# Attention: row-maxima units in two pairs of PSUM banks, turned scores in one pair, one semaphore per weight load

**Trace summary.** One profiled execution on the slowest core, in us unless ns is written; L12 is line 12 of the kernel. 1 busy time (PEld: TensorE's weight loads), 2 busy tenths in 40 slices (PEclk: granted clock), 3 DMA queues, 4 the chain that ended last, 5 costly groups with the idle time before them and its releaser, 6 DMA issues. The chain is left out here.

```text
span 2502.3 us, 33261 instructions
## 1 busy us (share of the span) xinstructions
PE 2365.6 (95%) x12542; PEld 1814.6 (73%) x12542; DVE 1656.7 (66%) x2124; ACT 1307.3 (52%) x1903; POOL 1333.4 (53%) x878
## 2 busy tenths in 40 slices
PE   7998899999999999999999999999899987878886
PEld 6876688888888888888888888888678764444434
DVE  6555887687588588588678678678465535555524
ACT  3314576477477467467567567657433223233554
POOL 2221498599499489589579669769622211000000
PEclk9999999999999999999999999999899998978999
DMA  5421333323233223333323323323134302000001
GB/s 136 97 74 53 110 114 103 92 94 120 78 110 118 79 96 113 90 104 111 89 95 109 101 93 111 97 92 102 55 77 105 95 14 79 1 2 2 2 2 48
DMA packets 163407, 204.09 MB, mean 82 GB/s; under 512 B 24396, under 2 KB 86224, under 8 KB 163120
## 3 DMA queue, kind: packets, MB, share of 16 engines
q1 hardware_dynamic: 163248, 201.96, 26.4%
HBM read 198.43 MB, written 3.15 MB: 81 GB/s over the span
## 5 line engine op out<-in xcount | busy, mean ns | idle before, releaser
L1930 POOL TENSOR_TENSOR mamba_w_lo<-mamba_raw,mamba_w_hi 128x512 fp32r<-128x512 f32 x272 | 436.2, 1613 | 289.0 <-ACT mamba_w_hi L1758 289.0
L76 PE MATMUL psum<-mamba_hT_lo,mamba_w_hi 128*128 128x512 f32 x1152 | 461.8, 401 | 5.6 <-DVE mamba_bc L2021 3.1
L77 PE MATMUL psum<-mamba_hT_hi,mamba_w_hi 128*128 128x512 f32 x1152 | 456.1, 396 | 0.0
L78 PE MATMUL psum<-mamba_hT_hi,mamba_w_lo 128*128 128x512 f32 x1152 | 456.1, 396 | 0.0
L1949 POOL TENSOR_SCALAR mamba_L<-mamba_A,mamba_ts 128x256 f32<-128x256 f32 (+1 forms) x256 | 334.3, 1320 | 0.1
L2053 DVE TENSOR_TENSOR mamba_L<-mamba_L,mamba_cb 128x1536 f32<-128x1536 f32 x128 | 302.0, 2359 | 22.2 <-ACT mamba_L L1807 16.4
L76 PEld LDWEIGHTS psum<-mamba_hT_lo,mamba_w_hi 128*128 128x128 f32 x1152 | 216.8, 188 | 55.8 <-DVE mamba_bc L2021 3.3
L2021 DVE SCALAR_TENSOR_TENSOR mamba_hid<-psum,mamba_cw,mamba_hid 128x1022 f32<-128x1022 f32 (+2 forms) x192 | 245.1, 1277 | 18.0 <-ACT mamba_hid L1765 13.5
L78 PEld LDWEIGHTS psum<-mamba_hT_hi,mamba_w_lo 128*128 128x128 f32 x1152 | 216.8, 188 | 52.4
L77 PEld LDWEIGHTS psum<-mamba_hT_hi,mamba_w_hi 128*128 128x128 f32 x1152 | 217.1, 188 | 49.2
L2080 DVE SCALAR_TENSOR_TENSOR mamba_zs_lo<-mamba_z,mamba_dgn,mamba_zs_hi 128x512 fp32r<-128x512 f32 x128 | 117.6, 923 | 171.9 <-ACT mamba_zs_hi L1830 171.9
(11 more groups left out here) (282 smaller groups left out, 4946.0 us busy)
## 6 DMA issues: line engine op xcount, KB each, us to landing
mamba_A<-mamba_a_dram SPq DMA_DIRECT2D x128, 512.0 KB, 4.4
mamba_raw<-in_win SPq DMA_DIRECT2D x144, 256.0 KB, 2.6
mamba_raw<-in_wout SPq DMA_DIRECT2D x128, 256.0 KB, 2.6
mamba_Eb<-mamba_e_dram SPq DMA_DIRECT2D x128, 128.0 KB, 3.0
ffn_raw<-in_w SPq DMA_DIRECT2D x80, 128.0 KB, 3.6
ffn_scl<-in_s SPq DMA_DIRECT2D x80, 128.0 KB, 3.7
ffn_scl<-in_s SPq DMA_DIRECT2D x86, 64.0 KB, 2.4
ffn_raw<-in_w SPq DMA_DIRECT2D x20, 256.0 KB, 2.6
```

What stands on the lines that cost most here:

```text
L76: e.matmul(out, wh, ml, start=start, stop=False)
L77: e.matmul(out, wh, mh, start=False, stop=False)
L78: return e.matmul(out, wl, mh, start=False, stop=stop)
L1930: e.tensor_tensor(w.lo[:, k % NSPLIT, :], raw[:, k % NRAW, :], w.hi_read[:, k % NSPLIT, :], ALU.subtract).then_inc(s["w_lo"], 1)
```

**Timings so far.**

- median of 3 runs: 2502.16 us (2501.52 to 2504.79)
- profiled execution, its own time: 2504.12 us
- profiled execution, its span: 2502.3 us
- attention, from its first loads to its last addition: about 2090 to 2435 us of the span
- of it the loop over 40 steps: about 2206 to 2435 us
- engines busy over the whole span: PE 95%, DVE 66%, ACT 52%, POOL 53%

**Reference program.**

```python
q = (hidden_states @ Wq.T).reshape(bsz, q_len, NH, HD).transpose(0, 2, 1, 3)
k = (hidden_states @ Wk.T).reshape(bsz, q_len, NKV, HD).transpose(0, 2, 1, 3)
v = (hidden_states @ Wv.T).reshape(bsz, q_len, NKV, HD).transpose(0, 2, 1, 3)
q = _apply_rope(q, cos, sin)
k = _apply_rope(k, cos, sin)
k = jnp.repeat(k, GROUPS, axis=1)
v = jnp.repeat(v, GROUPS, axis=1)
logits = jnp.einsum('bhqd,bhkd->bhqk', q, k) * scale
logits = jnp.where(causal[None, None], logits, jnp.finfo(logits.dtype).min)
... # softmax over the keys, product with v, product with Wo, residual
```

**Change tried.**

- Units alternate between banks 0, 1 and banks 2, 3; a unit waits for the reduction before the last, not the last.
- Turned scores all use banks 4, 5; each waits until both exponentials of the one before it are done.
- For sequence 1 the projections use bank 4 (the last one 5), the rotations bank 5, and the stacks banks 6, 7 in place of 2, 3; the waits follow, so each projection waits for the evacuation of the one before.
- Units beside the projections of sequence 1 are all issued ahead of a projection, and two of stage 1 more come before the loop. In a step with three units the second comes after the second turned score.
- The seven weight loads that shared one semaphore, waited for together ahead of the first projection, have one each for wk, wq, wv and wo and one for rot, cos and sin, waited for where each is first used; rot, cos and sin are issued ahead of wq.

```diff
--- before.py
+++ after.py
@@ -753,12 +753,12 @@
     UNIT = {u: k for k, u in enumerate(u for us in UNITS_OF for u in us)}
     UEND = list(itertools.accumulate(len(us) for us in UNITS_OF))
 
-    BESIDE = {0: {0: 2, 1: 2, 2: 2, 3: 1, 4: 1}, 1: {7: 1, 8: 1}}
-    WITHIN = {1: {0: 3, 1: 3}, 2: {1: 1, 2: 3, 3: 4, 4: 4, 5: 4}, 3: {6: 2, 7: 3, 8: 3, 9: 3, 10: 3, 11: 2},
+    BESIDE = {0: {0: 2, 1: 2, 2: 2, 3: 2}, 1: {7: 2, 8: 2}}
+    WITHIN = {1: {0: 2, 1: 2}, 2: {1: 1, 2: 3, 3: 4, 4: 4, 5: 4}, 3: {6: 2, 7: 3, 8: 3, 9: 3, 10: 3, 11: 2},
               4: {12: 3, 13: 3, 14: 3, 15: 3, 16: 2, 17: 2}, 5: {t: 2 for t in range(18, 26)},
               6: {t: 1 for t in range(26, 30)}, 7: {t: 1 for t in range(30, 34)}}
     MAXIMA_AT = {2: 1, 6: 2, 12: 3, 18: 4, 26: 5, 31: 6, 34: 7}
-    SLOTS = {0: (), 1: (0,), 2: (0, 2), 3: (0, 1, 2), 4: (0, 1, 2, 3)}
+    SLOTS = {0: (), 1: (0,), 2: (0, 2), 3: (0, 2, 3), 4: (0, 1, 2, 3)}
     with ExitStack() as ctx:
         c = Chip(nc, ctx, name)
         hT = c.sb("hT", [P, DT, TOK])
@@ -790,8 +790,8 @@
         rden = c.sb("rden", [P, QPK, 4])
         on = c.sb("on", [P, D])
         oT = c.sb("oT", [P, DT, P])
-        w_in, sel_in, mask_in, sel_cut, sel_ready, shifted_set, mask_ready, var_ready, rstd_ready, xn_ready, t_done, t_used = (
-            c.sem(s) for s in ("w_in", "sel_in", "mask_in", "sel_cut", "sel_ready", "shifted_set", "mask_ready", "var_ready",
+        wk_in, wq_in, rope_in, wv_in, wo_in, sel_in, mask_in, sel_cut, sel_ready, shifted_set, mask_ready, var_ready, rstd_ready, xn_ready, t_done, t_used = (
+            c.sem(s) for s in ("wk_in", "wq_in", "rope_in", "wv_in", "wo_in", "sel_in", "mask_in", "sel_cut", "sel_ready", "shifted_set", "mask_ready", "var_ready",
                                "rstd_ready", "xn_ready", "t_done", "t_used"))
         neg_set, proj, raw_ready, rotated, roped, hi_ready, lo_ready, placed, st_act, st_dve, v_set, \
             scored, peaked, m_turned, m_hi, m_lo, scored_t, exped, pv, og_ready, og_turned, normed, o_turned, \
@@ -809,7 +809,13 @@
             return ks[:, b, z, :] if z < NKV else qs[:, b, z - NKV, :]
 
         def stack_bank(b, z):
-            return z % 4 if b == 0 else 2 + z % 2
+            return z % 4 if b == 0 else 6 + z % 2
+
+        def proj_bank(b, i):
+            return 4 + i % 2 if b == 0 else 4 + (i == NR + 2)
+
+        def rot_bank(b, i):
+            return 6 + i % 2 if b == 0 else 5
 
         def half(h):
             return slice(h * HALF_T, (h + 1) * HALF_T)
@@ -826,7 +832,7 @@
         def beside(i):
 
             units = units_of(BESIDE, i)
-            return units[:-1], units[-1:]
+            return (units, []) if i < NR + 2 else ([], units)
 
         def unit_in(t, slot):
             units = units_of(WITHIN, t)
@@ -864,16 +870,19 @@
                                         src[half * NQ:(half + 1) * NQ, s % 2, :].bitcast(F32)
                                         ).then_inc(m_in[s % 2], 16)
 
-                for dst, src in ((wk, "wk"), (wq, "wq")):
-                    e.dma_start(dst[:], d[src].rearrange("(a p) n -> p a n", p=P)).then_inc(w_in, 16)
+                def weight(dst, name, sem):
+                    e.dma_start(dst[:], d[name].rearrange("(a p) n -> p a n", p=P)).then_inc(sem, 16)
+
+                weight(wk, "wk", wk_in)
                 for h in range(2):
                     e.dma_start(hmask[HALVES[h]], d["causal_add"].rearrange("(n p) k -> p n k", n=2)
                                 ).then_inc(mask_in, 16)
-                for dst, src in ((cos, "cos"), (sin, "sin"), (rot, "rot")):
-                    e.dma_start(dst[:], d[src]).then_inc(w_in, 16)
+                for dst, src in ((rot, "rot"), (cos, "cos"), (sin, "sin")):
+                    e.dma_start(dst[:], d[src]).then_inc(rope_in, 16)
+                weight(wq, "wq", wq_in)
                 e.dma_start(sel_raw, d["sel"]).then_inc(sel_in, 16)
-                for dst, src in ((wv, "wv"), (wo, "wo")):
-                    e.dma_start(dst[:], d[src].rearrange("(a p) n -> p a n", p=P)).then_inc(w_in, 16)
+                weight(wv, "wv", wv_in)
+                weight(wo, "wo", wo_in)
                 spare_rows(0)
                 spare_rows(1)
                 for s in range(NS):
@@ -914,9 +923,17 @@
                     n = b * NV + i
                     if i == 0:
                         e.wait_ge(t_used, (b + 1) * HALF_T)
-                    if n >= 2:
+                    if b and i < NR + 2:
+                        e.wait_ge(raw_ready, n)
+                    elif n >= 2:
                         e.wait_ge(raw_ready, n - 1)
-                    bank = 4 + n % 2
+                    if b and i == NR + 2:
+                        e.wait_ge(roped, SEQS * NR)
+                    if b == 0 and i < 2:
+                        e.wait_ge((wk_in, wq_in)[i], 16)
+                    if b == 0 and i == NR:
+                        e.wait_ge(wv_in, 16)
+                    bank = proj_bank(b, i)
                     if i < NR:
                         for a in range(DT):
                             w = wk[:, a, :] if i == 0 else wq[:, a, (i - 1) * P:i * P]
@@ -931,18 +948,24 @@
                 def rotate(b, i):
                     n = b * NR + i
                     e.wait_ge(raw_ready, b * NV + i + 1)
-                    if n >= 2:
+                    if b:
+                        e.wait_ge(roped, n)
+                    elif n >= 2:
                         e.wait_ge(roped, n - 1)
-                    e.matmul(ps[6 + n % 2], rot[:], raw[:, n % 2, :], start=True, stop=True).then_inc(rotated, 1)
-
-                def place(b, i, units=()):
+                    if n == 0:
+                        e.wait_ge(rope_in, 48)
+                    e.matmul(ps[rot_bank(b, i)], rot[:], raw[:, n % 2, :], start=True, stop=True).then_inc(rotated, 1)
+
+                def place(b, i):
                     n = b * NR + i
                     e.wait_ge(hi_ready, n + 1)
                     e.wait_ge(lo_ready, n + 1)
                     for z in stacks_of(i):
                         kept = st_act if z % 2 == 0 else st_dve
-                        if b:
+                        if b and z >= 2:
                             e.wait_ge(kept, STACKS // 2 + z // 2)
+                        elif b:
+                            e.wait_ge(roped, NR)
                         elif z >= 4:
                             e.wait_ge(kept, z // 2 - 1)
                         s = QPK + z if i == 0 else (z - NKV) % QPK
@@ -950,22 +973,20 @@
                         e.matmul(out, sel[:, 0, s, :], parts.hi[:, n % 2, :], start=True, stop=False)
                         e.matmul(out, sel[:, 1, s, :], parts.lo[:, n % 2, :], start=False, stop=True
                                  ).then_inc(placed, 1)
-                        if z == stacks_of(i)[1]:
-                            for u in units:
-                                score(*u)
 
                 def score(s, z):
                     b, qt = STEPS[s]
                     k, n = UNIT[s, z], P * (qt + 1)
-                    if k:
-                        e.wait_ge(peaked, k)
+                    if k >= 2:
+                        e.wait_ge(peaked, k - 1)
+                    bank = 2 * (k % 2)
                     for y in range(DEEP[s]):
                         for h in range(2):
-                            e.matmul(psum[:, h, y * n:(y + 1) * n], qs[HALVES[h], b, z + y, qt * P:(qt + 1) * P],
+                            e.matmul(psum[:, bank + h, y * n:(y + 1) * n], qs[HALVES[h], b, z + y, qt * P:(qt + 1) * P],
                                      ks[HALVES[h], b, 2 * ((z + y) // QPK) + h, 0:n], start=y == 0, stop=False)
                     for j in range(2):
                         for h in range(2):
-                            out = psum[:, h, 0:DEEP[s] * n].rearrange("p (y n) -> p y n", y=DEEP[s])
+                            out = psum[:, bank + h, 0:DEEP[s] * n].rearrange("p (y n) -> p y n", y=DEEP[s])
                             last = e.matmul(out[:, :, n - P:n], shifted[HALVES[h], P // 2 * (1 - j):P // 2 * (1 - j) + P],
                                             halfm[HALVES[h], j, :].unsqueeze(1).to_broadcast([P // 2, DEEP[s], P]),
                                             start=False, stop=j == 1)
@@ -982,12 +1003,12 @@
                     s, j, kt = QUADS[t]
                     b, qt = STEPS[s]
                     k = 2 * t + m
-                    if k >= 2:
-                        e.wait_ge(exped, 2 * k - 2)
+                    if k:
+                        e.wait_ge(exped, 2 * k)
                     if m == 0 and (j, kt) == (0, 0):
                         e.wait_ge(m_in[s % 2], 64 * (s // 2 + 1))
                     z = QPK * (2 * j + m)
-                    outs = [ps[2 + 2 * (k % 2) + h].rearrange("p (h q) -> p h q", h=QPK) for h in range(2)]
+                    outs = [ps[4 + h].rearrange("p (h q) -> p h q", h=QPK) for h in range(2)]
```

(23 more changed lines are left out.)

**Estimate beforehand.** TensorE was taken to bound attention almost throughout, its remaining waits counting nearly one for one. The terms -4.8 - 18 - 5 + 13 made about -15 us, so 2487 us, between 2467 and 2507.

**Effect.** New time over old: 0.9821, so faster.

| | before | after |
|---|---|---|
| median | 2503.47 us (2501.52 to 2511.65, 4 runs) | 2460.57 us (2456.90 to 2462.41, 4 runs) |
| ratio | 1 | 0.9821, 95% interval 0.9804 to 0.9838 |
| span of the profiled execution | 2502.3 us | 2460.4 us |

The kernel is 43 us faster. Cut at the same events, the two traces say where. Each piece is a difference of two start times read there: the first instruction of attention, the first evacuation of a projection, the first unit of row maxima, the first and the last exponential, and the last addition to x.

A forecast was written before the change was run, and what follows sets the result against it.

The forecast's parts named there:

- The loads: First projection of attention: it waits 4.79 us for the load of wo, which only the output product needs; -4.8 us.
- Waits for reductions: Attention: TensorE waits 8.7 and 9.4 us ahead of units for the reduction before; a second pair of banks takes off 18 us.
- The clock: Attention loop: granted clock 0.80 from 2300 us, 1.00 where TensorE is denser; winning back a part takes off some 5 us.
- one window of 50 us: From 2300 us: TensorE busy 43.9 of 50 us at clock 0.80, with 17 to 18 us of work at 1.2 GHz.
- The two terms for waits, -18 and +13: Attention: -18 us for waits on reductions removed, +13 us for waits on exponentials added by turned scores.
- The exponentials: Turned scores wait for both exponentials before; from step 16, 0.5 us uncovered in ten steps, 1.2 in six or seven: +13 us.
- The way to end slower: Exponentials uncovered in most of 80 turned scores, 0.6 us each or 48 us: about 2527 us; chance of slower 0.14.
- Sequence 1's narrower banks: Beside the projections of sequence 1: the narrower banks are taken as covered by units and placements there, with no time added.

**Why the prediction was right in its direction and wrong in its size.**

The main cause of the 43 us: TensorE no longer stops after each unit of row maxima for VectorE's reduction. With that one part undone and the rest of the change kept, the kernel took 2519.2 us in place of 2460.6. In the loop, first to last exponential, TensorE then needed 215.2 us in place of 175.2, at a mean granted clock of 0.91 in place of 1.00. The rest of the change gains nothing without this part: it left the kernel 16 us slower than before (2519.2 against 2503.1 us). So the 43 us are some 59 us less 16.

- *The forecast was 2487 us, 2467 to 2507, from -4.8 for the loads, -18 for the reductions, -5 for the clock and +13 for the exponentials.* Measured: 2460.6 us, under the range. Faster was right; the gain is 43 us where 15 were forecast.

- *The loads: -4.8 us, as the first projection no longer waits for the last weight load.* Right. From attention's first instruction to the first evacuation of a projection the traces show 23.8 and 19.7 us, so -4.1. With the joint wait put back into the kernel after, that stretch took 26.7 us (one run).

- *Waits for reductions: -18 us, one for one.* In the two traces of the loop these waits fell from 22.3 us in 31 pieces to 0.2. As a count of waits this was right, with two shapes of unit left out. As a price it is at the low end of what the runs allow. Much of the loop before ran at 1.2 GHz, where TensorE's slow work covers the time of the reductions: from 2243.5 to 2263.5 us it was busy 18.7 of 20 us at a clock of 0.50. In the kernel after with the units back in one pair and 111 idle transposes placed into TensorE's waits, the clock was 0.99 and the loop still took 208.6 us, 33.4 more than with two pairs; up to 15.0 of that can be the transposes' own time. So serial reductions cost 18 to 33 us at full clock.

- *The clock: 40% of one window of 50 us at 1.2 GHz, of which "some 5 us come off".* This is the step that failed. The two terms for waits, -18 and +13, make -5, and TensorE's idle time in the loop fell by 7.7 us, so they were near. But its busy time fell by 30.4 us, where the clock's term had 5. The forecast took one window, and only part of what even that window offered: 17 to 18 us of work at 1.2 GHz would have given back some 9. The windows ahead of it, 2206 to 2250 and 2250 to 2300 us, had clocks of 0.69 and 0.86 and were left out. Over the whole loop the clock was 0.86, and after it is 1.00 throughout: TensorE's busy time fell from 183.9 to 153.5 us for nearly the same instructions (two units, about a microsecond, moved ahead of the loop). That the low clock was bound up with the waits is shown by the kernels with one pair: with short idle transposes ahead of the waits the clock went from 0.91 to 1.00 (240 of them) and 0.99 (111), and work without the transposes from 175.5 us busy to 159.5 and 160.3. With two pairs it is 153.5, so 6 to 7 us of the busy time went with the waits and not with the clock.

- *The reductions and the clock are not separate gains, though the sum took them so.* The clock brought back alone, with serial reductions, gave only 12.8 us (2519.2 to 2506.4 us, the added transposes' time included). TensorE's work in the loop fell by 15.2 us, but its idle time and the transposes together rose from 39.7 to 48.3 us: at 2.4 GHz the engine reaches the next reduction sooner and waits there, though part of the rise may be transposes outside waits. Two pairs take away the waits and the cause of the low clock at once. The traces' split of the loop's 38.1 us into 30.4 us of busy and 7.7 us of idle time is therefore bookkeeping and not a price of each.

- *The exponentials: +13 us from turned scores in one pair.* Right in sign and kind; its size is shown only in part. TensorE's waits for exponentials rose from 2.9 us to 17.1 us in 30 pieces, up to 1.2 us each. In the kernel before with this part alone the time rose by 7.5 us (6 to 12 by the ratio's interval). There these waits rose to 13.1 us, but those for reductions fell from 22.3 to 17.9, so a part of the new waits takes the place of old ones. What the single pair costs where no reduction is waited for was not measured.

- *The way to end slower: exponentials uncovered in most of the 80 turned scores.* It did not come: TensorE's matmuls stood idle ahead of 30 of the 80, and 20 of these, 12.1 of the 17.1 us, lie behind 2300 us, where the steps have two units, one or none, as forecast.

- *Sequence 1's narrower banks are covered by units and placements.* Right with two pairs: from the first unit to the first exponential 60.5 us against 62.4. It needed them: with one pair the same stretch took 73.0 us, 10.6 more than before, with 10.2 us of waits for reductions against 4.9.

- *Another cause, that the new places of the units keep the clock,* fell: with the units of the kernel after put back to their steps and slots of before, the time was 2466.3 us and the loop's clock 0.99.

Two pages of the Trainium skill bear on this. "Perfetto Trace Analysis", section "Optimization Strategy", says that a gap that repeats on the engine that should be saturated can mean too little PSUM for the next tile. This trace agrees. Before, a unit of 384 columns began every 1.67 us behind a reduction of 0.96 us, and after, three reductions ran back to back in 2.69 us:

```profile
2238.85 0.44 PE L964 MATMUL psum<-attn_ks,attn_qs 64*128 64x384 f32 x2 [0.54 <-DVE attn_mx L1227]
2240.52 0.44 PE L964 MATMUL psum<-attn_ks,attn_qs 64*128 64x384 f32 x2 [1.06 <-DVE attn_mx L1227]
2242.20 0.44 PE L964 MATMUL psum<-attn_ks,attn_qs 64*128 64x384 f32 x2 [0.77 <-DVE attn_mx L1227]
...
2222.23 2.69 DVE L1244 TENSOR_REDUCE attn_mx<-psum 128x2 f32<-128x768 f32 x3 [0.23 <-PE psum L990]
```

"TensorE: Matmul & The Clock Gate", section "What's actually happening", says that the low clock is the default and activity releases it; the idle transposes that brought 0.91 to 1.00 agree.

What stays open is which pauses let the clock fall. In the loop, short waits for reductions did and short waits for exponentials did not: with the turned scores alone in one pair in the kernel before, the waits for exponentials rose by 10 us and the clock was 0.87 against 0.86. After the change it stayed at 1.00 from 2356 to 2364 us too, where TensorE was busy 4.6 of 8 us; before, it fell behind a stretch of 8.6 us with 5.3 busy. A mean share of busy time over such a stretch does not tell them apart. Nor do the waits alone. In the sequence-1 stretch after the change the mean clock was 0.94 with 0.2 us of waits for reductions. With the joint wait for the loads put back ahead of the first projection, the same stretch had the same waits to a tenth of a us and a clock of 1.00.

**What to carry to other kernels.**

Read the granted clock over the whole stretch that a change touches, not in one window, and price small waits of a matmul-bound loop together with it: at 1.2 GHz the waits look short because the work is slow. Where PSUM is short, give the second pair of banks to the producer whose consumer is slow and sits in a chain (here the reduction, 0.96 to 1.23 us for each unit), and serialise the one whose wait other work can cover. Count the price of the whole exchange: without the second pair the rest of the change left this kernel 16 us slower, and the second pair then brought 59. To test whether a clock is a cause, filler must lie in waits alone, or its own time spoils the run.

**What the runs showed of the hardware that was not expected.**

- The clock fell to 1.2 GHz before although no wait of TensorE near the loop's first fall was longer than 1.82 us, and stayed up after with 30 waits of up to 1.2 us in the loop.
- Idle transposes of 128x128, three at a time ahead of each unit of the loop in the kernel with one pair, brought the loop's clock from 0.91 to 1.00, and the kernel became slower all the same, by 7.5 us (2519.2 to 2526.7).
- The same order of work with the same waits had a clock of 0.94 in one kernel and 1.00 in another: 60.5 and 57.2 us for the sequence-1 stretch.
- The last of the weight loads, wo, ended 15.3 us behind the first issue before. In the new order of issue, with wq (1024 KB) behind the masks, rot, cos and sin, it ended 19.2 us behind it. The joint wait thus held TensorE 8.06 us in place of 4.79; the cause was not tested.
